# Moving two of three transpositions of a 30-step row iteration from TensorE to the DMA engines, in 16-bit halves

### Which function is being tuned?

```python
def step(h, _):
    h = h + 0.01 * jnp.tanh(h)
    h = h * jax.nn.sigmoid(h)
    h = _layernorm(h, ln_w, ln_b)          # over the 256 columns of a row
    h = jnp.einsum('bsc,dc->bsd', h, W) + b
    return (h, None)
x, _ = jax.lax.scan(step, x, None, length=30)
```

### What was edited?

For passes from 84 on, chunks whose number is not a multiple of three are marked far (`FAR`): 432 of the 666 passes. A far pass is transposed without TensorE. A float32 number is two 16-bit halves, and the DMA transposition works on 16-bit elements. ScalarE `split` (L1381) reads `h2` as 16-bit numbers, 128x1024 at a step of two, and writes all low halves and then all high halves to `hs`; SyncE `send` (L1216) writes `hs` to a DRAM buffer `turned` as 256 rows of 512 halves; SyncE `turn` (L1223) transposes it from there into `h2T`, where low and high halves come to lie side by side again. The product then reads `h2T` as before. `transposes` and `copy_t` remain for near passes.

The order changes with it: ScalarE does tanh(q), split(q-2) if far, silu(q-1), copy_t(q-3) if near; TensorE transposes(q) if near, product(q-4); VectorE's affine trails by two more passes; SyncE does send(q), then turn(q-2). `th`, `h1`, `hs` become rings of 3; `rs`, `cst`, `cmv` rings of 15. From pass 84 GpSimd takes the roots of three passes in one operation of six numbers per partition. `own` loads and `out` stores are moved to given passes of SyncE's list. `send` waits for the split and for the last turn of its DRAM buffer (five passes back); `turn` for its send and for the product five passes back.

```diff
+FAR0 = JOIN * LAG
+TURN = len(LATER)
+RT, RX, RV, G3 = 3, 5, TURN, 3
+NEAR_J = [j for j in range(NC) if j % 3 == 0]
+FAR = [q >= FAR0 and j not in NEAR_J for q, j in enumerate(ORDER)]
...
-        th, h1, h2, h2T = (sb(n, [P, U, CH * C]) for n in ("th", "h1", "h2", "h2T"))
+        th, h1, hs = (sb(n, [P, RT, CH * C]) for n in ("th", "h1", "hs"))
+        h2, h2T = (sb(n, [P, RX, CH * C]) for n in ("h2", "h2T"))
+        turned = nc.dram_tensor("turned", (RX, P, 2 * CH * C), U16).ap()
...
+            def send(q):
+                sp.wait_ge(s_split, q.of(FARS))
+                sp.nop(nofuse=True)
+                wait_count(sp, s_turned[q.u], q.of(TURNED, 1, 16))
+                sp.nop(nofuse=True)
+                sp.dma_start(turned[q.u, :, :], hs[:, q.t, :].bitcast(U16)).then_inc(s_sent[q.t], 16)
+
+            def turn(q):
+                sp.wait_ge(s_sent[q.t], q.of(SENT, 0, 16))
+                sp.nop(nofuse=True)
+                wait_count(sp, s_prod, q.of(PASS, RX))
+                sp.nop(nofuse=True)
+                sp.dma_start_transpose(h2T[:, q.u, :].bitcast(U16).rearrange("p (b n) -> p b n", n=2 * P),
+                                       turned[q.u, :, :].rearrange("p (l c) -> (p l) c", l=2)).then_inc(s_turned[q.u], 16)
...
+                if p.runs() and p.far:
+                    send(p)
+                q = p.on(-2)
+                if q.runs() and q.far:
+                    turn(q)
...
-            def root(q, u, w):
-                pool.wait_ge(s_ve, q + 1)
-                wait_count(pool, s_aff, q + 1 - U)
-                g.tensor_tensor(rs[:, u, 0:w], cmv[:, u, 0:w, 1], half_neg[:, 0:w], ALU.pow).then_inc(s_r, 1)
+            def root(q, count):
+                last = q.on(count - 1)
+                pool.wait_ge(s_ve, last.of(PASS))
+                wait_count(pool, s_aff, last.of(PASS, RV))
+                of = slice(q.v, q.v + count)
+                g.tensor_tensor(rs[:, of, :], cmv[:, of, :, 1], half_neg[:, 0:count * CH].rearrange("p (a c) -> p a c", c=CH),
+                                ALU.pow).then_inc(s_r, 1)
...
+                if q.n >= FAR0 and q.n % G3 == G3 - 1:
+                    root(q.on(1 - G3), G3)
...
+            def split(q):
+
+                act.wait_ge(s_silu, q.of(PASS))
+                wait_count(act, s_sent[q.t], q.of(SENT, 1, 16))
+                nc.scalar.activation(hs[:, q.t, :].bitcast(U16).rearrange("p (l c) -> p l c", l=2),
+                                     h2[:, q.u, :].bitcast(U16).rearrange("p (c l) -> p l c", l=2), ACT.Copy).then_inc(s_split, 1)
...
+                if p.runs():
+                    tanh(p)
+                q = p.on(-2)
+                if q.runs() and q.far:
+                    split(q)
+                q = p.on(-1)
+                if q.runs():
+                    silu(q)
+                q = p.on(-3)
+                if 4 <= q.n < ALL and not q.far:
+                    copy_t(q)
...
+                if 4 <= p.n < ALL and not p.far:
+                    transposes(p)
+                if 4 + 2 <= p.n < FAR0 + 2:
+                    product(p.on(-2))
+                if p.n >= FAR0 + 4:
+                    product(p.on(-4))
```

More of the change, by code:

```diff
@@ L120, with __init__, on, runs @@
 HS = 100.0
+class At:
+    def __init__(self, n, r=None):
+        self.n, self.r, self.j, self.w = n, r, None, 0
+        if 0 <= n < ALL:
+            self.j = ORDER[n]
+            self.w = SHORT if self.j == NC - 1 else CH
+            self.u, self.v, self.t = n % RX, n % RV, n % RT
+            self.far = FAR[n]
+    def on(self, d):
+        return At(self.n + d, self.r)
+    def runs(self):
+        return 0 <= self.n < ALL
+    def of(self, table, less=0, times=1):
+        n, rise = self.n, 0
+        if self.r is not None:
+            rise = table[n + TURN] - table[n]
+            assert all(table[n + k * TURN] == table[n] + k * rise for k in range(LOOPS))
+        first = times * (table[n] - less)
+        return first if self.r is None or not rise else self.r * (times * rise) + first
 class Chain:
@@ L1111, in scan_ffn @@
         s_pffn = sem("s_pffn")
+        s_split = sem("s_split")
+        s_sent = [sem(f"s_sent{n}") for n in range(RT)]
+        s_turned = [sem(f"s_turned{n}") for n in range(RX)]
         s_fin = sem("s_fin")
@@ L1311, in scalar, with step @@
-            iterate(act, step)
-            silu(ALL - 1, (ALL - 1) % U, SHORT)
-            for q in range(ALL - 3, ALL):
-                copy_t(q, q % U, width(ORDER[q]))
+            tanh(At(2))
+            tanh(At(3))
+            copy_t(At(0))
+            copy_t(At(1))
+            silu(At(2))
+            silu(At(3))
+            copy_t(At(2))
+            copy_t(At(3))
+            front_rows(2)
+            tanh(At(4))
+            def step(p):
+                if p.r is None and p.n < 5:
+                    return
+                if due(p, "share"):
+                    shares(due(p, "share")[0])
+                if due(p, "own"):
+                    own_tile(*due(p, "own")).then_inc(s_ownt, 1)
+                if due(p, "ready"):
+                    normalise(*due(p, "ready"))
+                if p.runs():
+                    tanh(p)
[5 more added lines that the diff above has]
+                    silu(q)
+                q = p.on(-3)
+                if 4 <= q.n < ALL and not q.far:
+                    copy_t(q)
```

339 lines of the change are left out of this document (175 added, 164 removed).

### What did one profiled run look like?

One profiled execution on the slowest core, in us unless ns is written; L12 is line 12 of the kernel. 1 busy time (PEld: TensorE's weight loads), 2 busy tenths in 40 slices (PEclk: granted clock), 3 DMA queues, 4 the chain that ended last, 5 costly groups with the idle time before them and its releaser, 6 DMA issues.

```text
span 3879.9 us, 43467 instructions
## 1 busy us (share of the span) xinstructions
PE 1696.2 (44%) x9198; PEld 1478.5 (38%) x9198; DVE 3100.7 (80%) x7292; ACT 2306.4 (59%) x3821; POOL 3146.6 (81%) x3300
## 2 busy tenths in 40 slices
PE   3400000000000000000000189999999999999999
PEld 2300000000000000000000068888888888888888
DVE  7477777777777777777778779999998877777787
ACT  4344444444444444444444468878878877777776
POOL 7777777777777777777777579999999989999997
PEclk8755555555555555555555589999999999999999
DMA  6366666666666666666666510000000000000000
GB/s 198 132 199 218 217 218 217 218 217 218 217 217 217 218 216 204 226 217 216 216 216 214 189 41 19 7 17 10 17 24 1 1 9 0 0 0 0 0 20 21
DMA packets 113331, 487.09 MB, mean 126 GB/s; under 512 B 36681, under 2 KB 38762, under 8 KB 96869
## 3 DMA queue, kind: packets, MB, share of 16 engines
q0 software_dynamic: 83824, 230.16, 20.1%
q1 hardware_dynamic: 27780, 253.74, 17.4%
q10 hardware_dynamic: 1536, 1.18, 0.1%
HBM read 249.79 MB, written 235.99 MB: 125 GB/s over the span
## 4 chain that ended last, share of the span: by engine, by line
POOL 39%; PE 35%; issue 16%; DMA 3%; DVE 3%; ACT 1%; DVEq 0%; POOLq 0%; ACTq 0%
POOL G L664 35%; PE ps L1558 27%; PE ps L1547 7%; DMA G<-haug,idx 3%; POOL h L1181 2%; POOL rs L1186 1%; PE psum L943 1%; DVE cst L1458 1%; DVE Hs L1475 1%; POOL S L1166 1%; POOL adz L644 0%; DVE cmv L1466 0%; DVE X L1483 0%; DVE Hs L1365 0%; DVE X L1369 0%
## 5 line engine op out<-in xcount | busy, mean ns | idle before, releaser
L664 POOL DMA_INDIRECT G<-haug,idx x1612 | 1524.8, 946 | 497.5 <-issue 486.4
L1558 PE MATMUL ps<-WT,h2T 128*128 128x256 f32 x5880 | 1397.4, 381 | 0.3 <-ACT h2T L1259 0.3
L1558 PEld LDWEIGHTS ps<-WT,h2T 128*128 128x128 f32 x5880 | 1063.3, 191 | 113.3 <-issue 0.5
L1181 POOL TENSOR_TENSOR h<-Hs,th 128x512 f32<-128x512 f32 x750 | 939.3, 1253 | 100.8 <-ACT th L1271 94.8
L900 DVE TENSOR_TENSOR_SCAN RS<-keep,psum 128x845 f32<-128x845 f32 x496 | 940.4, 1898 | 0.2
L985 PE MATMUL psum<-AD,ones 128*128 128x512 f32 x2 | 2.1, 1142 | 2051.6 <-DVE AD L1002 2051.6
L1475 DVE SCALAR_TENSOR_TENSOR Hs<-ps,rs,b 128x256 f32<-128x256 f32 x1470 | 675.6, 460 | 234.3 <-PE ps L1558 233.2
L571 ACT ACTIVATE G<-RS 128x845 f32<-128x845 f32 x496 | 782.2, 1724 | 26.6 <-DVE RS L900 25.5
L985 PEld LDWEIGHTS psum<-AD,ones 128*128 128x128 f32 x2 | 0.5, 312 | 2051.9 <-DVE AD L1002 2051.9
L563 ACT ACTIVATE decay<-el,ZC 128x4 f32<-128x4 f32 x124 | 37.0, 299 | 1045.5 <-DVE el L870 1045.5
L1186 POOL TENSOR_TENSOR rs<-cmv,half_neg 128x2 f32<-128x2 f32 x750 | 540.2, 720 | 34.4 <-DVE cmv L1466 32.1
(11 more groups left out here) (160 smaller groups left out, 1085.9 us busy)
## 6 DMA issues: line engine op xcount, KB each, us to landing
sums<-G SPq DMA_DIRECT2D x124, 1716.0 KB, 6.6
G<-haug,idx POOLq DMA_INDIRECT x1612, 2.9
haug<-G SPq DMA_DIRECT2D x7, 924.0 KB, 3.7
X<-x SPq DMA_DIRECT2D x7, 784.0 KB, 23.5
own<-haug SPq DMA_DIRECT2D x5, 924.0 KB, 4.6
adz<-G SPq DMA_DIRECT2D x4, 830.5 KB, 35.6
G<-adz SPq DMA_DIRECT2D x1, 3224.0 KB, 11.2
out<-X SPq DMA_DIRECT2D x2, 1568.0 KB
```

The lines of the kernel that those rows point to most:

```text
L664: pool.indirect_dma_start(out=G[:, u, t, :], out_offset=None, in_=haug[:, :], in_offset=bass.IndirectOffsetOnAxis(ap=idx[:, i % 2, u * T + ...
L1181: g.tensor_tensor(h1[:, u, 0:w * C], chunk_rows(Hs, j, w), th[:, u, 0:w * C], ALU.add).then_inc(s_add, 1)
L1558: last = nc.tensor.matmul(ps_g[u][:, a * C:(a + 1) * C], h2T[:, u, (a * 2 + k) * P:(a * 2 + k + 1) * P], WT[:, k, :], start=(k == 0), stop ...
```

### How fast was the old version?

| | before |
|---|---|
| median of 3 runs | 3880.45 us (3877.94 to 3881.11) |
| profiled execution, first to last instruction | 3879.9 us |
| PE / PEld busy | 44% / 38% |
| DVE / ACT / POOL busy | 80% / 59% / 81% |
| TensorE clock, attention stage (slices 2 to 22) | 0.5 of full speed |
| TensorE clock, iteration (slices 25 to 40) | 0.9 and above |

### What was expected?

TensorE was taken to bound the kernel. Passes 84 to 386 give -24 us, 387 to 653 -59, the last 96 +12, longer drain +3: total -68, from 3879.9 to 3812 us, range 3768 to 3965.

### Did it help?

The edit saved 1.9% of the run time.

The changed kernel takes 3807.18 us (median of 4 runs, 3805.38 to 3810.51) against 3880.78 us of the kernel before in the same comparison (3877.94 to 3882.11): ratio 0.9813, 95% interval 0.9801 to 0.9825, or 74 us less. The forecast was 3812, with a range of 3768 to 3965.

A forecast was written before the change was run, and what follows sets the result against it.

The forecast's parts named there:

- B: Passes 387 to 653, rounds of fifteen: TensorE bounds at 2.09 us a pass; forecast 1.87, saving 59 us.
- the root's circle: Dependencies from add through split, send, turn and product to a later root, within nine passes: pace at least (8.7 + X)/7 = 1.87.
- rival 3: ScalarE's split runs at the wide-step rate, 2.09 us instead of 1.03: +307 us, 4187; chance 0.05.
- X: Time from a turn's issue on SyncE to its landing: between 3.8 and 6.5 us, 4.4 taken.
- Rival 1: The turn lands late: at X = 6.0, +70 us, 3950; decides from X = 5.4 on; chance 0.28.
- Rival 2: ScalarE and TensorE, in-order at one pace, lose at missed handovers: only -21 us, 3859; chance 0.18.
- Rival 4: The DMA transposition does not run in parallel, landing after 11.2 us: about +1180 us, 5060; chance 0.04.
- the first circle: SyncE's list: turn(q-2) behind send(q), one turn and an issue per three passes; pace at least (X + 0.5)/3 = 1.63.
- Alone this is worth 0: GpSimd's joined roots, 0.44 us a pass instead of 0.71, gain nothing by themselves, as TensorE bounds.
- Stage A: Passes 84 to 386: 2.20 to 2.12 us a pass, floors ScalarE 2.06 and VectorE 2.01; saving 24 us.
- Stage C: Last 96 passes, eight chunks in turn: circle from tanh to affine, (8.45 + X)/6 = 2.14; pace 2.02 to 2.15, +12 us.
- Rival 5: TensorE's clock falls to its lower level of 1.2 GHz, pace 3.6 or more: some +1000 us; chance 0.02.

The follow-up runs named there:

- e2_all_near: Changed kernel with no pass far: all transposed on TensorE, no split, send or turn; joined roots, new order and rings stay. 3872.22 us, ratio 0.9979 to the kernel before.
- e8_nearly_all_far: Changed kernel with every full chunk far from pass 84 on, only the short one near. 3933.66 us, ratio 1.0133 to the kernel before.
- e1_roots_apart: Changed kernel with the roots taken pass by pass again instead of three passes joined. 3836.14 us, ratio 0.9893 to the kernel before.
- e7_half_far: Changed kernel with only odd chunks far in passes 84 to 383, the rest as changed. 3807.78 us, ratio 0.9806 to the kernel before.
- e10_small_transfers: Changed kernel with output stored chunk by chunk and the late own loads issued tile by tile, three passes apart. 3792.65 us, ratio 0.9784 to the kernel before.
- e4_turn_first: Changed kernel with SyncE's two issues exchanged everywhere, turn(q-2) before send(q). 3802.42 us, ratio 0.9805 to the kernel before.

### Why was the prediction right?

The time, 3807.18 against 3812, is right in the main for the reason given: TensorE bound B, and taking transpositions off it gave nearly all of the gain. What should bound B behind that was not: the forecast had the root's circle through the turn at 1.87, and the kernel runs on TensorE's floor. That the total is only 5 us off is partly luck, since B's 14 us of extra gain are set against 5 us less in A, 2 more in C and 2 more at the change-over.

- *The bound before, and the split.* TensorE bound B, and taking 0.43 us off two passes of three moved it (e2_all_near: nothing in B without that). The split took 1.04 us for 1.03 taken; rival 3 is out. The Trainium skill (SBUF — State Buffer, Door 1: The DMA port swizzle) is agreed with: with four accesses to each 16-byte line the split runs at about the copy's rate, 1.043 us against 0.596 for half the elements, so 0.45 us for 512 more where the copy's slope gives 0.43.
- *X was mis-sized:* 4.4 taken, 3.3 measured, and a plain transfer of 256 KB 3.8 taken and 2.4 measured (the send). I went by loads and stores of the first stage; the iteration's transfers land sooner, and why is not shown. With X = 3.3 the root's circle is (8.7+3.3)/7 = 1.71 and no longer binds: B falls to the engines' floors of 1.80 and 1.78, measured 1.817 (the forecast's lower end had 1.82). That is the 14 us by which B did better (267*0.053). The issue of a turn was taken at 0.35 us or more and holds SyncE's list for 1.28; in B that costs nothing, since SyncE has time to wait there. Rival 1's condition, X from 5.4 on, never held as a median, only behind bulk transfers (7.9 us at most); the pieces of a turn came out as assumed, (499785-36681)/432 = 1072 small packets per far pass in the page's count.
- *Rival 2* was right to be feared and did not come: with two engines at 99% the pace in B is only 0.017 above the higher floor.
- *Rival 4* is out: eight blocks of 128x128 land in 3.3 us. The figure for one block (the Trainium skill, VectorE: DVE Perf Modes, The three transpose paths) does not add up block by block here.
- *The DMA engines and SyncE's list* I had inside rival 1 and the first circle only. A far pass takes 2.1 us of the DMA engines and 2.2 us of SyncE's list; in B the engines are at 0.78. One of the two is the next bound, as e8_nearly_all_far shows, and SyncE's list is the likelier.
- *Joined roots:* 1.33 us for six, as forecast. e1_roots_apart shows that without them GpSimd would bound B, at 1.883. "Alone this is worth 0" was wrong by up to 8 us in A.
- *Stage A:* 2.12 forecast, 2.150 measured, and not for the reason given. ScalarE's floor isn't it (e7_half_far); with small transfers two profiles give 2.121 and 2.140. The forecast also had TensorE's waits for turns long only in C; they are 38.1 us in A and 20.9 in C. The term that it left out is the bulk transfer among the turns: `own` loads and `out` stores share SyncE's list and the DMA engines with the turns, and I moved them in the order without pricing what stands behind them.
- *Stage C:* the number (2.15 for 2.18) is right through two errors. With the measured X the circle gives (8.45+3.3)/6 = 1.96; between stalls it is 2.11, so the other pieces are longer than summed; and stalls with the clock's fall bring the rest. The runs separate the two: 0.13 less with small transfers (e10_small_transfers), and 2.11 to 1.96 between stalls with the turn in front (e4_turn_first).
- *Rival 5* was priced as all or nothing, on gaps of tenths of a microsecond. It happened in small: the gaps of 2 to 9 us are followed by some microseconds at the lower level, at most 5 us of lost clock in C ((1-0.94)*59 + (1-0.99)*148) and 13 in A ((1-0.98)*651), against 1.00 before. These are upper bounds: a part of the low clock falls into time in which TensorE is idle anyway, as in 3644 to 3648 us.
- *The change-over at pass 84* was taken at 0 and cost 5 us, while the longer drain, taken at 3, cost 0.2: the two passes by which products and affine trail are paid where they begin. e2_all_near, with the same order and no transfers, starts A 2.6 us late. As the product moves from two to four passes behind, TensorE has holes of 1.26, 2.94 and 1.93 us and then a slow product:

```profile
2447.26 1.99 PE L1682 MATMUL ps<-WT,h2T 128*128 128x256 f32 x8 [1.26 <-ACT h2T L1375]
2452.20 0.66 PE L1668 MATMUL ps<-ident,h 128*128 128x128 f32 x4 [2.94 <-ACT h L1369]
...
2456.51 3.04 PE L1682 MATMUL ps<-WT,h2T 128*128 128x256 f32 x8 [1.93 <-DMA h2T<-turned]
```

- *The chances* are 0.02 off their own cases: those give 0.64 for faster and 0.31 for slower, where 0.62 and 0.33 are written.

### What carries over to other kernels?

When work moves from a full engine to DMA, price four things apart: the latency of the new transfer against the number of independent pieces in turn, its share of the DMA engines, the time that its issues hold the issuing engine's list, and whatever bulk transfer stands in the same list, which should be cut small first. Here fifteen chunks hid 3.3 us and eight did not. Leaving the stage with eight chunks alone gained 12 us as the kernel stood; with small transfers and the turn in front, both ways come to the same pace (2.027 against 2.026). Relief of the second-fullest engine shows most of its worth only together with relief of the fullest. And a wait of a few microseconds on TensorE costs more than its length, since the clock is down when work returns.

### What did the runs show of the hardware that I had not expected?

- A DMA transposition of 256 KB of 16-bit elements from DRAM lands after 3.3 us, but its issue holds the issuing engine's list for 1.28 us, against 0.34 us for the plain transfer of the same size.
- Behind a bulk store one such issue took 4.24 us and the landing rose to 7.9 us. The share of the DMA engines was 1.18 in those 4 us, though its mean over the stage was 0.67.
- The granted clock went from 1.00 to 0.50 during a gap of 6.9 us in TensorE's work, and the product after it ran at that level (3648 to 3652 us) before 1.00 was granted again. Behind the gap of 8.7 us in stage A eight products took 3.78 us instead of 1.9.
